# Second gather stage of a graph network kernel: VectorE copies a tile per four slots, by a maximum over one element; transfers of 112 and 13 rows; h2 in another order of columns

## The diff under test

In the second gather stage VectorE's tiles now lie in slots 8, 12, 16, ...; ScalarE's stay in 9, 14, .... The tables of row addresses are made for all slots and loaded for each stage. VectorE's copy of a row (64 partitions x 4 bytes) is a maximum over an axis of one element, in both gather stages. Transfers of 125 rows with large rows are issued as 112 and 13 rows. The load of x is issued in the first gather stage behind its tenth edge load, and the first block ends when the address tables are stored. h2 is made on contiguous columns and begins with the first quarter of the means. The aggregation of the first batch norm is done in two parts.

```diff
+    def halves_of_rows(engine, to, of, landed):
+        engine.dma_start(to[0:112], of[0:112]).then_inc(landed, 16)
+        engine.dma_start(to[112:NP], of[112:NP]).then_inc(landed, 16)
...
+        C_EVERY = {BY_DVE: 4, BY_ACT: 5}
+        C_SLOT = {BY_DVE: 8, BY_ACT: 9}
...
         def by_dve(to, of):
-            return nc.vector.tensor_copy(to, of)
+            return nc.vector.tensor_reduce(to, of.unsqueeze(2), AX, ALU.max)
...
-                        sp.dma_start(src_rows[:, :], src_v).then_inc(s_src, 16)
-                        sp.dma_start(dst_rows[:, :], dst_v).then_inc(s_dst, 16)
+                        halves_of_rows(sp, src_rows, src_v, s_src)
+                        halves_of_rows(sp, dst_rows, dst_v, s_dst)
                         sp.dma_start(base_in[:, :], first_v, allow_slow_non_contiguous=True).then_inc(s_first, 16)
-                        sp.dma_start(x_nodes[:, :], x_v.rearrange("p t c -> p (t c)")).then_inc(s_x, 16)
                         sp.wait_ge(at_made, 3)
-                        sp.dma_start(copied_at_dram, at_rows[:, :, :]).then_inc(copied_at_stored, 16)
+                        for n, j in enumerate((BY_DVE, BY_ACT)):
+                            halves_of_rows(sp, copied_at_dram[j].rearrange("(sb q) p -> sb (q p)", q=S), at_rows[:, n, :],
+                                           copied_at_stored)
+                        halves_of_rows(sp, sent_at_dram, sent_rows, copied_at_stored)
+                        sp.wait_ge(copied_at_stored, 96)
...
+                        if slots < BODY:
+                            dve.wait_ge(stats_done, EARLY)
+                            nc.vector.bn_aggr(early[:, :], stats[:, 0:6 * EARLY])
...
-                    nc.vector.bn_aggr(moments[:, :], stats[:, :]).then_inc(mean_in, 1)
+                    chain.link(nc.vector.bn_aggr(moments[:, :], stats[:, 6 * EARLY:6 * G]))
...
-                        sp.dma_start(x1_v[:, i * PT * D:(i + 1) * PT * D],
-                                     x_nodes[:, i * PT * D:(i + 1) * PT * D]).then_inc(x1_stored, 16)
+                        halves_of_rows(sp, x1_v[:, i * PT * D:(i + 1) * PT * D], x_nodes[:, i * PT * D:(i + 1) * PT * D],
+                                       x1_stored)
...
-                    pe.wait_ge(means_done, 3)
-                    pe.wait_ge(last_mean_done, 1)
...
-                            nc.tensor.matmul(PS[0:D, s, 0:CN].rearrange("f (t p) -> f t p", t=CT),
-                                             W2_sb[:, :], table_t[:, ds((i * S + s) * CT, CT), :],
+                    for c in range(CHUNKS):
+                        quarters = -(-(c + 1) * CN // QUARTER)
+                        pe.wait_ge(means_done, min(quarters, 3))
+                        if quarters == 4:
+                            pe.wait_ge(last_mean_done, 1)
+                        if c >= S:
+                            pe.wait_ge(h2_ready, c + 1 - S)
+                        nc.tensor.matmul(PS[0:D, c % S, 0:CN], W2_sb[:, :], table[:, c * CN:(c + 1) * CN],
+                                         start=True, stop=True).then_inc(h2_put, 1)
...
                         for j in range(TG):
-                            if g in COPIED and j in (BY_DVE, BY_ACT):
+                            if j in (BY_DVE, BY_ACT) and copied_in(g, j):
                                 continue
...
-                        sp.dma_start(out_v[:, i * PT * D:(i + 1) * PT * D],
-                                     x_nodes[:, i * PT * D:(i + 1) * PT * D]).then_inc(y_stored, 16)
+                        halves_of_rows(sp, out_v[:, i * PT * D:(i + 1) * PT * D], x_nodes[:, i * PT * D:(i + 1) * PT * D],
+                                       y_stored)
```

More of the change, by code:

```diff
@@ L185, in gnn_kernel @@
         SENT_SLOT, BY_SP, SENT_STEP, SENT_FROM = 11, 4, 8, 2
-        copied_at = sb(ctx, "copied_at", [2 * PERIODS + 1, BODIES, P], int32)
+        C_EVERY = {BY_DVE: 4, BY_ACT: 5}
+        C_SLOT = {BY_DVE: 8, BY_ACT: 9}
+        C_TILES = {j: BODY // each for j, each in C_EVERY.items()}
+        A_ROW = {BY_DVE: 0, BY_ACT: PERIODS}
+        C_ROW = {BY_DVE: 0, BY_ACT: C_TILES[BY_DVE]}
+        SENT_ROW = max(2 * PERIODS, sum(C_TILES.values()))
+        copied_at = sb(ctx, "copied_at", [SENT_ROW + 1, BODIES, P], int32)
+        copied_at_in_c = ctx.enter_context(nc.semaphore("copied_at_in_c"))
         rows_sent = sb(ctx, "rows_sent", [P, D])
@@ L192, in gnn_kernel, with load_copied_at, copy_rows @@
         shares_out = ctx.enter_context(nc.semaphore("shares_out"))
-        copied_at_dram = nc.dram_tensor("copied_at_scratch", (SB, 3, P), int32, kind="Internal").ap()
+        copied_at_dram = {j: nc.dram_tensor(f"copied_at_scratch{j}", (G, P), int32, kind="Internal").ap()
+                          for j in (BY_DVE, BY_ACT)}
+        sent_at_dram = nc.dram_tensor("sent_at_scratch", (SB, P), int32, kind="Internal").ap()
+        def load_copied_at(sp, j, row, first, each, loaded):
+            tiles = BODY // each
+            sp.dma_start(copied_at[row:row + tiles, :, :],
+                         copied_at_dram[j][first:first + each * (tiles * BODIES - 1) + 1:each, :]
+                         .rearrange("(k t) p -> t k p", t=tiles)).then_inc(loaded, 16)
         COPIED = [g for g in range(COPIED_SLOT, G, EVERY)]
-        def copy_rows(engine, kind, row, k, T, step, copy, to, copied):
-            row = PERIODS * row + T
+        def copy_rows(engine, kind, first_row, k, T, step, copy, to, place, copied):
+            row = first_row + T
             _, columns = nc.values_load_multi_w_load_instructions(
@@ L203, in copy_rows @@
             for n, column in enumerate(columns):
-                last = copy(to[:, T % 2, step * STEP + n:step * STEP + n + 1].bitcast(mybir.dt.uint8),
+                last = copy(to[:, place, step * STEP + n:step * STEP + n + 1].bitcast(mybir.dt.uint8),
                             table_bytes[:, ds(column - TABLE_AT, WORD)])
@@ L314, in gnn_kernel @@
                 src_rows = sb(prep, "src_rows", [SB, S * EG], int32)
+                at_rows = sb(prep, "at_rows", [SB, 2, S * P], int32)
+                sent_rows = sb(prep, "sent_rows", [SB, P], int32)
                 iota_i = sb(prep, "iota_i", [P, WIN], int32)
@@ L374, in _ @@
                         nc.vector.memset(table[:, TABLE_POOL:], 0.0)
-                        dve.wait_ge(s_src, 16)
+                        dve.wait_ge(s_src, 32)
                         for q in range(S):
@@ L380, in _ @@
                         for row, j in enumerate((BY_DVE, BY_ACT)):
-                            nc.vector.tensor_scalar(at_rows[:, row, :], index_tiles(src_rows)[:, COPIED_SLOT % S, j, :],
+                            nc.vector.tensor_scalar(at_rows[:, row, :].rearrange("sb (q p) -> sb q p", q=S),
+                                                    index_tiles(src_rows)[:, :, j, :],
                                                     float(WORD), float(TABLE_AT), ALU.mult, ALU.add).then_inc(at_made, 1)
-                        nc.vector.tensor_copy(at_rows[:, 2, :], index_tiles(src_rows)[:, SENT_SLOT % S, BY_SP, :]
+                        nc.vector.tensor_copy(sent_rows[:, :], index_tiles(src_rows)[:, SENT_SLOT % S, BY_SP, :]
                                               ).then_inc(at_made, 1)
@@ L402, in gnn_kernel @@
             moments = sb(here, "moments", [P, 2])
+            early = sb(here, "early_moments", [P, 2])
+            EARLY = G - S
             mean = sb(here, "mean", [P, 1])
@@ L488, in body @@
                             if isinstance(k, int) and k == 0 and s == RING:
[L489 to L495, removed]
+                                halves_of_rows(sp, x_nodes, x_v.rearrange("p t c -> p (t c)"), s_x)
+                                for j in (BY_DVE, BY_ACT):
+                                    load_copied_at(sp, j, A_ROW[j], COPIED_SLOT, EVERY, copied_at_loaded)
+                                sp.dma_start(copied_at[SENT_ROW:SENT_ROW + 1, :, :],
+                                             sent_at_dram[SENT_SLOT // S::PERIODS, :].unsqueeze(0)
                                              ).then_inc(sent_at_loaded, 16)
@@ L592, in turn_x @@
                         if chunks_of(k, s):
-                            pe.wait_ge(s_x, 16)
+                            pe.wait_ge(s_x, 32)
                             pe.wait_ge(zt_taken, s + 1)
@@ L672, in body @@
                                     act.wait_ge(copied_at_loaded, 32)
-                                copy_rows(act, mybir.EngineType.Activation, 1, k, s // EVERY, s % EVERY, by_act, rows_act,
-                                          act_copied)
+                                copy_rows(act, mybir.EngineType.Activation, A_ROW[BY_ACT], k, s // EVERY, s % EVERY, by_act,
+                                          rows_act, s // EVERY % 2, act_copied)
                     all_bodies(act, body)
@@ L744, in copy_steps @@
                                     dve.wait_ge(copied_at_loaded, 32)
```

(72 more changed lines are left out.)

12 lines of the change are left out of this document (5 added, 7 removed).

## The computation

```python
# layer 0
h   = concat([x[src], edge_attr]) @ W1 + b1          # 400000 x 64
msg = silu(batchnorm(h, g1, be1))                    # mean and variance over all edges
agg = segment_sum(msg, dst) / max(count(dst), 1)
h2  = concat([x, agg]) @ W2 + b2
x1  = layernorm(x + silu(batchnorm(h2, g2, be2)))
# layer 1
agg = segment_sum(relu(x1[src] + edge_attr), dst)
out = layernorm(x1 + relu(((1 + eps) * x1 + agg) @ W3.T + b3))
```

## Baseline

| | before |
|---|---|
| median of 3 runs | 8042.92 us (8042.84 to 8044.86) |
| the profiled execution's own time | 8043.11 us |
| its span | 8041.3 us |
| POOL (GpSimd) busy | 5517.2 us, 69% |
| PE (TensorE) busy | 5355.3 us, 67% |
| ACT (ScalarE) busy | 4301.8 us, 53% |
| DVE (VectorE) busy | 4281.7 us, 53% |
| from 60 to 3620 us: POOL, DVE busy | 2700.14 us, 2069.01 us |
| from 4400 to 7960 us: POOL, DVE busy | 2694.45 us, 1532.07 us |

### Profiler output for the unedited kernel

One profiled execution on the slowest core, in us unless ns is written; L12 is line 12 of the kernel. 1 busy time (PEld: TensorE's weight loads), 2 busy tenths in 40 slices (PEclk: granted clock), 3 DMA queues, 4 the chain that ended last, 5 costly groups with the idle time before them and its releaser, 6 DMA issues. The chain is left out here.

```text
span 8041.3 us, 177896 instructions
## 1 busy us (share of the span) xinstructions
PE 5355.3 (67%) x24080; PEld 3186.8 (40%) x24080; DVE 4281.7 (53%) x36231; ACT 4301.8 (53%) x33393; POOL 5517.2 (69%) x5724
## 2 busy tenths in 40 slices
PE   5666566666665666668985767776667677666766
PEld 3333333333333333337982434433334344434334
DVE  4555555555555555558984444444444444444444
ACT  3555555555555555556765555555555555555553
POOL 6777777777777777771003777777777777777774
PEclk8666666666666666668996555555555555555555
DMA  3333333333333333335661222222222222222221
GB/s 106 84 86 84 86 84 86 84 86 84 86 84 86 84 86 84 86 79 161 199 175 43 56 56 56 56 56 56 56 56 56 56 56 56 56 56 56 56 56 39
DMA packets 793626, 626.16 MB, mean 78 GB/s; under 512 B 538824, under 2 KB 619230, under 8 KB 791710
## 3 DMA queue, kind: packets, MB, share of 16 engines
q1 hardware_dynamic: 563108, 322.48, 15.1%
q0 software_dynamic: 182784, 190.44, 10.6%
q10 hardware_dynamic: 46450, 102.55, 3.8%
HBM read 505.87 MB, written 109.09 MB: 76 GB/s over the span
## 5 line engine op out<-in xcount | busy, mean ns | idle before, releaser
L1387 POOL DMA_INDIRECT X<-x_scratch,src_idx x2847 | 2735.6, 961 | 897.4 <-issue 849.9
L521 POOL DMA_INDIRECT Z<-in_x_dram,src_idx x2853 | 2734.3, 958 | 889.2 <-issue 862.6
L236 ACT ACTIVATE a_rows_by_act<-table 64x4 uint8 x15488 | 1529.3, 189 | 964.2 <-issue 964.2
L236 ACT ACTIVATE rows_by_act<-table 64x4 uint8 x15872 | 1567.1, 189 | 816.7 <-issue 816.6
L239 DVE COPY rows_by_dve<-table 64x4 uint8 x15872 | 1224.7, 193 | 951.9 <-issue 950.5
L576 PE MATMUL PS<-ident,Z 128*128 128x128 f32 x2853 | 633.3, 370 | 1406.1 <-DMA Z<-in_x_dram,src_idx 1373.0
L239 DVE COPY a_rows_by_dve<-table 64x4 uint8 x15488 | 1201.7, 193 | 589.2 <-issue 588.9
L1412 PE MATMUL PS<-X,ident 128*128 128x320 f32 x942 | 645.9, 787 | 1062.2 <-DMA X<-x_scratch,src_idx 1062.2
L609 PE MATMUL PS<-ZT,W_sb 128*64 128x320 f32 x2500 | 1306.7, 670 | 0.0
L576 PEld LDWEIGHTS PS<-ident,Z 128*128 128x128 f32 x2853 | 432.4, 186 | 1670.6 <-issue 1189.8
L1398 PE MATMUL PS<-E,ident 128*128 128x320 f32 x1250 | 879.5, 806 | 1.7 <-ACT table L1470 1.7
(11 more groups left out here) (161 smaller groups left out, 4396.4 us busy)
## 6 DMA issues: line engine op xcount, KB each, us to landing
Z<-in_edge_attr_dram SPq DMA_DIRECT2D x625, 160.0 KB
E<-in_edge_attr_dram SPq DMA_DIRECT2D x625, 160.0 KB, 2.2
h_scratch<-h_ring ACTq DMA_DIRECT2D x312, 320.0 KB
hT<-h_scratch SPq DMA_DIRECT2D x312, 320.0 KB, 3.3
rows_sent<-in_x_dram SPq DMA_DIRECT2D x3840, 0.2 KB
rows_sent<-x_scratch SPq DMA_DIRECT2D x3840, 0.2 KB
Z<-in_x_dram,src_idx POOLq DMA_INDIRECT x2853
X<-x_scratch,src_idx POOLq DMA_INDIRECT x2847
```

The lines of the kernel that those rows point to most:

```text
L236: return nc.scalar.activation(to, of, ACT.Copy)
L521: nc.gpsimd.indirect_dma_start(out=Z[:, r, j, 0:D], out_offset=None, in_=x, in_offset=bass.IndirectOffsetOnAxis(ap=src_idx[:, n:n + 1], ax ...
L1387: nc.gpsimd.indirect_dma_start(out=X[:, r, j, :], out_offset=None, in_=x1_dram, in_offset=bass.IndirectOffsetOnAxis(ap=src_idx[:, n:n + 1] ...
```

## Expected

Both gather stages were taken as bound by GpSimd, the rest as lying outside the loops; gains of 39 + 10 + 18 + 8 + 17 + 3 = 95 us gave 7948 us, range 7915 to 7985.

## On the chip

Change in run time: -1.4%.

The kernel took 7927.44 us (median of 4 runs, 7926.03 to 7928.96) against 8042.88 us before (4 runs): 115.4 us less, a ratio of 0.9857 with a 95% interval of 0.9839 to 0.9874. The profiled execution took 7926.66 us, its span is 7924.9 us, 116.4 us shorter than before.

The account below looks back on a forecast made before the run.

Parts of the forecast that it names:

- 31 gathers fewer, 39 us (31 x 1.26): Second gather stage: VectorE tiles in every fourth slot, 155 for 124, take 31 gathers at 1.26 us off GpSimd's path, 39 us.
- I count nothing else: VectorE's row copy by maximum: assumed to cost what a copy costs (76 ns), with no gain counted for it.
- 125 rows: start 10, x1 store 18, last output store 8 us: Transfers outside the loops: 112 and 13 rows give two to three times the bandwidth; start also need not wait for x.
- h2, 17 us: Node stage, TensorE's h2: 44.17 us on strided columns after all means; contiguous and started a quarter early gains 17 us.
- The aggregation split, 3 us: Aggregation of the first batch norm: splitting it was listed as a gain of 3 us.
- The first gather stage, nothing: First gather stage's loop: the forecast's sum held no gain for it.
- Slower, should a maximum cost twice a copy: Both gather stages: VectorE slot needs 7.0 us against 5.7 us, about 8800 us in total; slower was given 0.04.

## Afterwards

### Why the prediction was right, and where its terms were off

The forecast was 7948 us, faster, with a range of 7915 to 7985 us, as a sum of gains of 95 us; measured were 115.4 us, in the profiled executions 116.4 us. The direction and the range held, and the stage that GpSimd paces gave the largest part, as forecast. By the stretches of the profiles, us gained:

| part | forecast | measured |
|---|---|---|
| second gather stage | 39 | 55.8 |
| h2 (node stage) | 17 | 27.2 |
| store of x1 between the stages | 18 | 17.8 |
| last output store | 8 | 8.0 |
| start, to the first gather | 10 | 6.9 |
| aggregation (last gather of the first stage to the node stage) | 3 | -9.3 |
| first gather stage | nothing | 9.9 |

The main cause of the outcome is the second gather stage, which lost 55.8 us: GpSimd issues 31 gathers fewer, 39 us, and the other 2816 start every 1.2596 us instead of 1.2655 us, 16.6 us. With the 31 gathers put back alone the kernel took 28.9 us more, and with `tensor_copy` put back alone 24.5 us more. The shape of the transfers comes next (32.7 us at its three places; with 125 rows put back 44.2 us more), then h2 (27.2 us; put back 24.9 us more). The split aggregation works against them: without it the kernel was 7.2 us faster.

That the total came within 21 us is in part luck: gains of 27 us more than forecast in the second stage and h2, and 9.9 us in the first stage, stand against 16 us less than forecast at the aggregation and the start. It is chance as well that the five parts undone one by one add up to 115.3 us: the 125 rows put back cost the start 9.3 us more than the change had gained there, since the new first block waits for stores that are then slow, and the 31 gathers put back cost less than 39 us, since the rest became shorter.

- **31 gathers fewer, 39 us (31 x 1.26).** Right as a mechanism. GpSimd issues gathers back to back (0.30 us between two in every row of the stage, at most 0.32 us), so a gather less is its interval less. Put back alone they cost 32.8 us of this stage. VectorE kept up, as forecast: two copy steps follow each other in 4.14 us with 5.7 us to a slot.
- **"I count nothing else" for the maximum.** This is the term that was put at nothing and was not: the second stage lost 55.8 us, not 39. With the maximum, 32 copies take 2.12 us instead of 2.43 us, and the remaining gathers start every 1.2596 us instead of 1.2655 us: 2816 x 0.0059 = 16.6 us. With `tensor_copy` put back alone the stage was 18.6 us longer again. A maximum followed by a further one that makes the step as long as a copy step gave 18.3 us back too (up to 4.5 us of it by its own effect on gathers), so in this stage it is in the main the length of the step and not the kind of instruction. The way from there to GpSimd: gathers over 0.99 us (236 before, 108 after, 238 with the padding, of some 2700) are those at whose start, from 0.24 us before to 0.15 us after it, VectorE began a one-hot instruction, one of 0.39 us with two operands in SBUF, or with the padding the added maximum. One-hots met 292 gathers so before and 177 after; those that began later in a gather left it at 0.94 to 0.97 us. The Trainium skill's page GPSIMD Engine Reference, section Specifications, says that GpSimd's access to SBUF is shared with VectorE and meets contention with VectorE instructions that run in a 2-port mode or have two SBUF inputs; for the two inputs the traces agree, with gathers of up to 1.37 us for 0.94 us beside a one-hot. The 27 gathers that only the added maximum made long, with one SBUF input, are not in that sentence. Why the shorter step moves the one-hots away from the starts of gathers, and why only that moment counts, was not tried and stays open. A count of long gathers against what ran on VectorE could have been had from the trace before: its gathers average 961 ns where a single one takes 940 to 950.
- **125 rows: start 10, x1 store 18, last output store 8 us.** Measured 6.9, 17.8 and 8.0 us. The argument from the rows held: the DMA engines were busy 0.30 of their time at 116 GB/s while x1 was stored, and 0.81 at 263 GB/s after; with 125 rows put back in two column pieces, 0.31 at 117 GB/s. The Trainium skill's page DMA: Bandwidth & Descriptors, section on why a DMA increments its semaphore by 16, says that the number of engines used is the largest up to 16 that divides the slowest dimension of both sides. By that rule my estimate is 5 engines for 125 rows, 16 for 112 and 13 for 13; 5 of 16 is 0.31, and the trace agrees with its 0.30 and 0.31. The start fell 3 us short because the load of x was not the only thing before the first gather: VectorE makes the indices until 20.88 us (before until 25.89 us), and the block now also waits for the stores of the address tables, issued from 13.98 to 18.9 us; the next block's loads go out at 22.07 us. SyncE's wait for the stores ended near 21.7 us, so I estimate from these times that they cost the start about 1 us; no run took them away.
- **h2, 17 us.** Measured 27.2 us. Both halves were there, together larger: h2 begins 12.3 us after the shares are asked for, not 22.9 us (10.7 us), and takes 28.5 us with its waits, not 44.2 us (15.7 us). TensorE runs without a gap on strided columns, 1.76 us a chunk at a granted clock of 0.50 (1.2 GHz) as at 1.00 (2.4 GHz); on contiguous ones a chunk takes 1.67 us at 0.50 and 0.84 us at 1.00. The forecast didn't ask what the clock would be; it was at 1.00 for most of h2. ScalarE's write fell from 1.13 to 0.67 us and VectorE's statistics from 1.03 to 0.67 us; had they stayed strided, they would have held a chunk above the 0.84 us.
- **The aggregation split, 3 us.** Wrong in sign. The term took the aggregation to lie on the path and never read its length or what ran beside it. In one piece it took 17.08 us, but beside a store of the counts and GpSimd's clearing, 10.55 us, after which the next stage began 8.65 us later, before as after. The early piece, 16.93 us, stands on VectorE ahead of the last slots' one-hot; TensorE waited 7.87 us for it, and with TensorE the counts, the clearing and the stage's end. The last gather of the first stage came 16.9 us earlier than before, the node stage only 7.6 us. With the aggregation in one piece again the stretch behind the last gather was 11.3 us shorter and the kernel 7.2 us faster.
- **The first gather stage, nothing.** It lost 9.9 us. With `tensor_copy` put back it took 3.7 us more, with the padded step nothing more, and executions of the same code of this stage lie 5 us apart; the cause of most of the 9.9 us stays open.
- **Slower, should a maximum cost twice a copy.** It costs less: 66 ns against 76 ns for each of 32 in a row.

### What to carry to other kernels

When an engine issues back to back, its interval is the price of everything: look at how the durations of its instructions scatter, and at what another engine begins at the start of the long ones, before a change on that other engine is put down as free. What a part costs when it is undone alone need not be what it gained; the stretches of the profiles say where each was gained. An independent piece of work moved ahead "into idle time" delays what stands behind it on the same engine; ask what in that queue the end of the stage waits for. For large transfers read the busy share of the DMA engines while nothing else runs: a share far below one with many bytes waiting says that the shape, here its number of rows, leaves engines unused.

### What the runs showed of the hardware

- 32 copies of 64 x 4 bytes on VectorE took 2.43 us by `tensor_copy` and 2.12 us by a maximum over one element (mean time of one instruction 193 and 139 ns).
- Writing 64 x 500 floats at a distance of 400 bytes cost ScalarE 1.13 us for 0.67 us, and reading them cost VectorE's statistics 1.03 us for 0.67 us.
- TensorE's pass over 128 x 500 floats at that distance took 0.88 us at both granted clocks; over contiguous ones 0.83 us at 0.50 and 0.42 us at 1.00.
- A gather on GpSimd, 0.94 us, took up to 1.37 us when a VectorE instruction with two SBUF operands began between 0.24 us before and 0.15 us after its start, and up to 1.18 us when a maximum over 64 x 256 with one operand began within 0.10 us of it; over 2700 gathers that was 25 us after and 41 us before (the sum of what the long ones took over 0.945 us).
- The aggregation of the statistics of 625 slots, 128 x 3750, took 17.08 us on VectorE, 4.6 ns for each of the 3750, where the statistics instruction that fills them took 1.5 ns for each of its 320 (0.49 us for 128 x 320).
